# One core, graph attention layer: layer norm, node tables and edge counts made in one stage, unit list and node parts made in the scatter stage

## The chip, the cores and the metric

The kernel runs on one core of a Trainium2 chip. The metric is device microseconds of one launch; lower is better. The core's engines work side by side and meet through semaphores: PE (matrix products), DVE (vector work), ACT (activations and copies), POOL (here fills, small sums and indirect transfers) and SP (here transfers only). DMA engines shared by all of them move the data.

## The reference

6250 nodes and 100,000 edges, 128 features each, 8 heads of 16. Edges are sorted by `dst`; the softmax and the sums run over `src`.

```python
h = jnp.maximum(_layernorm(x), 0.0)
ni, nj = h[src], h[dst]
hidden = ni @ ni_w.T + ni_b + (nj @ nj_w.T + nj_b) + (edge_features @ e_w.T + e_b)
hidden = jnp.where(hidden >= 0, hidden, 0.2 * hidden).reshape(E, 8, 16)
attn_logits = jnp.einsum('ehd,hd->eh', hidden, attn_proj)
attn_scores = segment softmax of attn_logits over src
messages = concat([nj, edge_features]) @ msg_w.T + msg_b
agg = segment_sum(messages * attn_scores, src)
return x + agg @ out_w.T + out_b
```

## The kernel before

The work is a row of stages, each a function; between two of them `t.meet()` (line 86) frees the semaphores and all engines wait for each other. A tile is 128 nodes (NT = 50 tiles, also called buckets), a group is 512 edges (196 groups, J = 4 columns of 128 edges, so 784 edge columns).

`tables` (line 249) loads the ids `src` and `dst` (`meta_i`) and x on SP, the weights on ACT. DVE casts the ids (line 428), PE turns them (line 402), DVE takes the layer norm's statistics (line 433), copies the turned ids out (line 456) and makes from them the bucket number of each edge (`hi_bf`, line 464). Then it runs 25 rounds of two node tiles: DVE normalises (line 491), PE transposes (line 411), ACT takes the ReLU (line 389), PE multiplies by three weight matrices at once (line 417), DVE adds biases and writes `node_a` in SBUF and `bm_out` (lines 498 and 500), and SP stores `bm_out` as the table `t.bm` (line 335). In each round DVE also makes a one-hot of the buckets of 31 edge columns (line 508), laid out column by column, 50 buckets next to each other.

`buckets` (line 521): DVE finds each group's lowest and highest `dst`, PE turns these (lines 580 to 592), PE counts the edges of each bucket by 98 matmuls of ones with the one-hot (line 600), DVE splits `node_a` into three bf16 parts (lines 653 and 655), makes from the counts the first row of each bucket and a list of 256-row units (lines 658 to 694). SP stores the list to DRAM and loads it back in other layouts (lines 706 to 712), and DVE writes `tile_base` (line 696).

`edges` (line 716) is the scatter stage, four buffers deep (R = 4). `staggered` (line 200) writes out each engine's order: in slot v an engine does each step of its list for group v minus the step's lag. Per group: SP loads edge features and a window of `t.bm`; PE transposes the features (line 917) and the one-hot of `dst` (line 925), multiplies (lines 955 and 961), and ranks the edges by bucket (`rank_edges`, lines 933 to 942, reads of the bucket one-hot); ACT copies (lines 890, 895 and 900); DVE makes the `dst` one-hot (line 982), splits the window, finds each edge's place (lines 1003 to 1018) and takes the linear part of the logits (`line`, line 1024); POOL scatters the four columns of rows to `sorted_rows` (line 850). A row buffer is free again when its earlier scatter has landed; ACT (line 899) and DVE (line 1015) wait for that. An alternative branch for unsorted edges exists and does not run here.

After it `logits` (line 1074) reads sorted rows by unit, eight groups deep; `spread_of_logits`, `maxima`, `sums` and `output` follow.

## Time and profile before

| what | us |
|---|---|
| median of 3 runs (2064.42 to 2067.1) | 2065.92 |
| the profiled execution | 2066.32 |
| its span | 2064.5 |
| `tables`, to DVE's first step of the next stage | 147.0 |
| `buckets`, from there to DVE's first step of `edges` | 62.5 |

A profile is one execution. Busy time is how long an engine ran instructions; the idle time before an instruction is put down to what ended it. L with a number is a line of the kernel. The timeline lists instructions by start; the lines view sums those of one line; the windows view gives busy time in a stretch.

### The profile page before, as it was taken

To read this page: it belongs to the slowest core of one execution; us is meant where nothing else is said; L and a number is where in the kernel's file an instruction comes from. 1 tells how busy PE (TensorE), PEld (TensorE's weight loads), DVE (VectorE), ACT (ScalarE), POOL (GpSimd) and SP (SyncE) were. 2 spreads that over 40 slices of the span, in tenths; PEclk is the share of its full clock that TensorE was granted. 3 is DMA by queue.
4 is the path that set the end of the run, shared out by engine and by line. 5 is a ranking of instruction groups with operands and counts; after the bars stand their busy time and mean duration, and the time that the engine had idled before them with its cause. 6 is when DMAs were issued, how large, how long until landed. Compare 5 with 4: busy or idle time off the path is not lost. (4 is left out here: it accounts for less than half of the span.)

```text
span 2064.5 us, 54951 instructions
## 1 busy us (share of the span) xinstructions
PE 1591.0 (77%) x14343; PEld 1278.0 (62%) x14344; DVE 1483.3 (72%) x3764; ACT 793.7 (38%) x1328; POOL 1155.0 (56%) x1711
## 2 busy tenths in 40 slices
PE   0443888888888888888888864888888854888887
PEld 0212666666666666666666654777777744777776
DVE  2984766666666666666666653888888895888887
ACT  0110334434333444443333433766667631222222
POOL 0000577777777777777777773222222214777775
PEclk9996899999999999999999996999999986999999
DMA  3120565555555555555555544666666627777773
GB/s 98 58 69 1 169 192 187 181 185 184 186 187 185 187 181 191 180 186 186 185 187 185 187 142 118 151 153 154 153 155 154 153 72 192 195 194 194 195 195 101
DMA packets 358292, 330.64 MB, mean 160 GB/s; under 512 B 36058, under 2 KB 304668, under 8 KB 358258
## 3 DMA queue, kind: packets, MB, share of 16 engines
q1 hardware_dynamic: 258402, 188.03, 34.4%
q0 software_dynamic: 37632, 112.05, 15.0%
q10 hardware_dynamic: 62224, 30.16, 5.9%
q8 instruction: 15, 0.25, 0.1%
q14 instruction: 19, 0.16, 0.0%
HBM read 208.06 MB, written 122.44 MB: 160 GB/s over the span
## 5 line engine op out<-in xcount | busy, mean ns | idle before, releaser
L850 POOL DMA_INDIRECT sorted_rows<-rows,place x784 | 784.1, 1000 | 250.3 <-issue 167.7
L955 PE MATMUL psum<-w_edge,feat_t 128*128 128x256 f32 x1568 | 477.9, 386 | 0.0
L900 ACT COPY rows<-psum 128x1024 f32<-128x1024 f32 x196 | 198.4, 1012 | 572.9 <-DMA sorted_rows<-rows,place 475.4
L961 PE MATMUL psum<-windows,dst_hot_t 128*128 128x256 bf16 x2352 | 395.5, 276 | 0.0
L1513 PE MATMUL psum<-wm,one_s 128*128 128x136 f32 x1792 | 268.2, 293 | 58.8 <-DVE one_s L1531 29.4
L961 PEld LDWEIGHTS psum<-windows,dst_hot_t 128*128 128x128 bf16 x2352 | 227.2, 97 | 128.1 <-issue 0.6
L1498 POOL TENSOR_TENSOR wm<-msg,wm 128x512 f32<-128x512 f32 x224 | 235.8, 1057 | 116.5 <-ACT wm L1476 60.6
L1513 PEld LDWEIGHTS psum<-wm,one_s 128*128 128x128 f32 x1792 | 225.0, 192 | 101.9 <-issue 99.0
L955 PEld LDWEIGHTS psum<-w_edge,feat_t 128*128 128x128 f32 x1568 | 236.5, 188 | 10.8
L1016 DVE TENSOR_TENSOR place<-place_f,pad_off 128x4 int32<-128x4 f32 x196 | 32.2, 164 | 289.7 <-DMA sorted_rows<-rows,place 288.2
L1172 POOL TENSOR_TENSOR rel_bf<-half,tile_base 128x4 bf16<-128x4 f32 x224 | 44.7, 199 | 317.2 <-DMA half<-sorted_rows 317.2
L1141 PE MATMUL psum<-nodes,one_t 128*128 x1792 | 220.5, 220 | 0.0
L1155 ACT ACTIVATE away<-psum,less_p 128x512 bf16<-128x512 f32 x224 | 153.9, 687 | 157.9 <-PE psum L1123 147.8
L1141 PE MATMUL psum<-node_a,one_t 128*128 x896 | 183.2, 221 | 37.8 <-issue 37.8
L925 PE MATMUL psum<-ident_bf,dst_hot 128*128 128x128 bf16 x784 | 78.1, 222 | 157.1 <-DVE dst_hot L982 157.1
L1144 PE MATMUL psum<-half,ident 128*128 128x128 f32 x896 | 197.6, 302 | 0.0
L1543 DVE TENSOR_TENSOR nodes<-nodes,psum 128x136 f32 x448 | 131.8, 294 | 53.2 <-PE psum L1513 14.9
L925 PEld LDWEIGHTS psum<-ident_bf,dst_hot 128*128 128x128 bf16 x784 | 45.6, 98 | 200.8 <-DVE dst_hot L982 200.6
L1476 ACT ACTIVATE wm<-shared,less_top 128x32 f32 (+1 forms) x224 | 71.9, 321 | 241.1 <-PE psum L1513 240.3
L1161 ACT ACTIVATE one_t<-away,ones 128x512 bf16<-128x512 bf16 x224 | 159.1, 711 | 0.0
L1531 DVE TENSOR_TENSOR one_s<-rel,psum 128x512 f32<-128x512 f32 x224 | 152.4, 681 | 5.0 <-issue 5.0
L917 PE MATMUL psum<-ident,feat 128*128 128x128 f32 x784 | 125.4, 283 | 36.8 <-DMA feat<-in_edge_attr 36.8
(176 smaller groups left out, 2757.0 us busy)
## 6 DMA issues: line engine op xcount, KB each, us to landing
half<-sorted_rows SPq DMA_DIRECT2D x448, 140.0 KB, 2.7
feat<-in_edge_attr SPq DMA_DIRECT2D x195, 256.0 KB
msg<-sorted_rows ACTq DMA_DIRECT2D x224, 128.0 KB, 3.5
msg<-sorted_rows SPq DMA_DIRECT2D x224, 128.0 KB, 3.4
windows<-dst_table SPq DMA_DIRECT2D x196, 128.0 KB, 2.1
sorted_rows<-rows,place POOLq DMA_INDIRECT x784
dst_table<-bm_out SPq DMA_DIRECT2D x50, 128.0 KB, 1.7
out<-node_a SPq DMA_DIRECT2D x12, 256.0 KB
```

Source lines behind the costliest of these rows:

```text
L850: nc.gpsimd.indirect_dma_start(out=t.rows[:, :], out_offset=bass.IndirectOffsetOnAxis(ap=place[:, u, j:j + 1], axis=0), in_=rows[:, u, j * ...
L900: nc.scalar.copy(rows_view(u), prod_view(u)).then_inc(rows_ready[u], 1)
L955: last = nc.tensor.matmul(to, feat_t[:, u % 2, j * P:(j + 1) * P], t.w_edge[:, :], start=True, stop=not near)
L961: last = nc.tensor.matmul(to, dst_hot_t[:, u % 2, j * P:(j + 1) * P], part, start=False, stop=k == 2)
L1141: last = nc.tensor.matmul(to, one_t[:, u, j * P:(j + 1) * P], part, start=k == 0, stop=k == 2 and not on_tensor(u))
L1144: last = nc.tensor.matmul(to, t.ident[:, :], half[:, u, j * H2:j * H2 + D], start=False, stop=True)
L1155: nc.scalar.activation(away[:, u % 2, :], rel_ps[u], ACT.Abs, bias=t.less_p[:, :]).then_inc(away_ready[u], 1)
L1161: nc.scalar.activation(one_t[:, u, :], away[:, u % 2, :], ACT.Relu, bias=t.ones[:, 0:1], scale=-1.0).then_inc(one_t_ready[u], 1)
L1498: nc.gpsimd.tensor_tensor(tiles[:, :, 0:D].rearrange("p j (h d) -> p j h d", d=HD), msg[:, u, :].rearrange("p (j h d) -> p j h d", j=J, d=HD),
L1513: last = nc.tensor.matmul(sum_ps[u][:, (j // K) * WM:(j // K + 1) * WM], one[:, u, j * P:(j + 1) * P], wm[:, u % 4, j * WM:(j + 1) * WM], ...
L1531: v.tensor_tensor(one[:, u, :].rearrange("p (j n) -> p j n", j=J), over(t.rel[:, ds((i * W + u) * J, J)], P), under(lane_ps, J), ALU.is_eq ...
L1543: v.tensor_tensor(acc, acc, sum_ps[u][:, q * WM:(q + 1) * WM], ALU.add).then_inc(added, 1)
```

## The change

`tables` and `buckets` become one stage, in a new order. SP starts the id loads as soon as the two id buffers are filled and loads the first half of x; ACT loads the other half before any weight. DVE works on the ids first, makes the one-hot by 50 compares of all 784 columns with one bucket number each (so bucket by bucket, 784 columns next to each other), and only then takes the statistics of x. PE counts and spreads the groups' bases before the first node tile. In the node loop ACT copies two of the three products out, and DVE adds one bias; the other bias is left for later. Splitting `node_a` (with that bias) and making the unit list go into DVE's order in `edges`: a tile every fourth group, the list once after group 7. SP stores the list before the last four groups' loads and loads it back at the end of `edges`. The ranking reads the bucket-by-bucket one-hot with six matmuls instead of eleven. `logits` holds four head-sum buffers instead of eight.

```diff
-        t.hot = t.shared[:, 0:pl.EC * pl.NT // 2].bitcast(BF16).rearrange(
-            "p (c b) -> p c b", b=pl.NT)
+        words = pl.EC * pl.NT // 2
+        t.hot = t.shared[:, 0:words].bitcast(BF16).rearrange("p (b c) -> p b c", b=pl.NT)
+        t.spare = t.shared[:, words:3 * pl.ST * H]
...
-                sp.wait_ge(cleared, 4)
+                sp.wait_ge(ids_cleared, 2)
...
-                sp.dma_start(xs[:, 0:pl.WHOLE_N, :], t.x[0:pl.WHOLE_N * P, :].rearrange(
+                sp.dma_start(xs[:, 0:x_half, :], t.x[0:x_half * P, :].rearrange(
                     "(t p) f -> p t f", p=P)).then_inc(x_loaded, 16)
-                sp.dma_start(xs[0:pl.REST_N, pl.WHOLE_N, :],
-                             t.x[pl.WHOLE_N * P:pl.N, :]).then_inc(x_loaded, 16)
+                sp.wait_ge(zero_ready, 1)
...
+                act.dma_start(xs[:, x_half:pl.WHOLE_N, :], t.x[x_half * P:pl.WHOLE_N * P, :].rearrange(
+                    "(t p) f -> p t f", p=P)).then_inc(x_loaded, 16)
+                act.wait_ge(x_cleared, 1)
+                act.dma_start(xs[0:pl.REST_N, pl.WHOLE_N, :],
+                              t.x[pl.WHOLE_N * P:pl.N, :]).then_inc(x_loaded, 16)
...
-                def body(i):
-                    for u in range(U):
-                        act.wait_ge(turned[u], i + 1)
-                        wait_used(act, projected[u], i)
-                        nc.scalar.activation(h_t[:, u, :], turn_ps[u],
-                                             ACT.Relu).then_inc(h_ready[u], 1)
-                repeat(act, NT // U, body)
+                def rectify(i, u):
+                    act.wait_ge(turned[u], i + 1)
+                    wait_used(act, projected[u], i)
+                    nc.scalar.activation(h_t[:, u, :], turn_ps[u], ACT.Relu).then_inc(h_ready[u], 1)
+
+                def to_tables(i, u):
+                    act.wait_ge(projected[u], i + 1)
+                    wait_used(act, bm_stored[u], i * 16)
+                    nc.scalar.copy(t.node_a[:, ds((i * U + u) * D, D)], proj_ps[u][:, 0:D])
+                    nc.scalar.copy(bm_out[:, u, 0:D], proj_ps[u][:, D:2 * D]).then_inc(copied[u], 1)
+
+                staggered(act, ROUNDS, [(0, rectify), (1, to_tables)], U)
...
+                pe.wait_ge(hot_ready, 1)
+                n = pl.EC // CH
+                per = max(k for k in range(1, 17) if n % k == 0)
+
+                def count_edges(c, k, last):
+                    return nc.tensor.matmul(hist, t.ones_bf[:, :],
+                                            t.hot[:, :, ds((c * per + k) * CH, CH)],
+                                            start=isinstance(c, int) and c + k == 0, stop=last)
+
+                for k in range(per):
+                    count_edges(0, k, False)
+                with pe.Fori(1, n // per - 1) as c:
+                    for k in range(per):
+                        count_edges(c, k, False)
+                for k in range(per):
+                    last = count_edges(n // per - 1, k, k == per - 1)
+                last.then_inc(counted, 1)
...
+                for b in range(NT):
+                    last = v.tensor_scalar(t.hot[:, b, :], hi_bf[:, :], float(b), None, ALU.is_equal)
+                last.then_inc(hot_ready, 1)
+
+                dve.wait_ge(x_loaded, 48)
...
+                v.tensor_tensor(t.node_bias[:, :], t.node_bias[:, :], bias_in[:, 0, :],
+                                ALU.add).then_inc(weights_scaled, 1)
...
+                def to_table(i, u):
+                    dve.wait_ge(copied[u], i + 1)
+                    v.tensor_tensor(bm_out[:, u, D:2 * D], proj_ps[u][:, 2 * D:3 * D], msg_bias[:, :],
+                                    ALU.add).then_inc(bm_ready[u], 1)
...
+                staggered(dve, ROUNDS, [(0, normalise), (2, to_table)], U)
...
-                chain.then(v.tensor_tensor(t.node_a_rest, t.node_a[:, :],
-                                           high_part(t.node_a[:, :]), ALU.subtract))
-                chain.then(v.tensor_tensor(low_half(t.node_a_rest), t.node_a_rest,
-                                           high_part(t.node_a_rest), ALU.subtract))
...
+                def store_units():
+                    sp.wait_ge(units_found, 1)
+                    with nc.allow_non_contiguous_dma("a few hundred numbers"):
+                        for to, of in ((t.unit_row_d, row_i), (t.unit_bucket_d, bucket_i),
+                                       (t.unit_base_d, base)):
+                            sp.dma_start(to.rearrange("(c p) -> p c", p=P), of[:, :]).then_inc(units_stored, 16)
...
+                    store_units()
...
-                    c0 = (i * R + u) * JN
+                    c0 = (i * R + u) * J
                     wait_next_row(pe, i, u)
-                    nc.tensor.matmul(rank_ps[:, 0:JN], t.before_bf[:, :], hot[:, ds(c0, JN)],
+
+                    def own(first, n):
+                        return t.hot[:, :, ds(c0 + first, n)].rearrange("p b j -> p j b")
+
+                    def to_later(j):
+                        return own(j, 1).to_broadcast([P, J - j, NT])
+
+                    nc.tensor.matmul(rank_ps[:, 0:NT], t.before_bf[:, :], own(0, 1),
+                                     start=True, stop=True)
+                    nc.tensor.matmul(rank_ps[:, NT:JN + NT], t.ones_bf[:, :], to_later(0),
                                      start=True, stop=False)
-                    for j in range(J - 1):
-                        for k in range(j + 1, J):
-                            nc.tensor.matmul(rank_ps[:, k * NT:(k + 1) * NT], t.ones_bf[:, :],
-                                             hot[:, ds(c0 + j * NT, NT)], start=False,
-                                             stop=j == J - 2)
-
-                    for j in range(J):
-                        last = nc.tensor.matmul(rank_ps[:, JN:JN + NT], t.ones_bf[:, :],
-                                                hot[:, ds(c0 + j * NT, NT)],
-                                                start=j == 0, stop=j == J - 1)
+                    nc.tensor.matmul(rank_ps[:, NT:JN], t.before_bf[:, :], own(1, J - 1),
+                                     start=False, stop=False)
+                    for j in range(1, J):
+                        last = nc.tensor.matmul(rank_ps[:, (j + 1) * NT:JN + NT], t.ones_bf[:, :],
+                                                to_later(j), start=False, stop=j == J - 1)
                     last.then_inc(ranked[u], 1)
...
-                    v.tensor_tensor(rank[:, :], rank[:, :], hot[:, ds(col * NT, JN)],
+                    v.tensor_tensor(rank[:, :].rearrange("p (j b) -> p j b", j=J),
+                                    rank[:, :].rearrange("p (j b) -> p j b", j=J),
+                                    t.hot[:, :, ds(col, J)].rearrange("p b j -> p j b"),
...
+                def split_nodes(i):
+                    a = t.node_a[:, ds(i * D, D)]
+                    rest = t.node_a_rest[:, ds(i * D, D)]
+                    v.tensor_tensor(a, a, t.node_bias[:, :], ALU.add).then_inc(node_biased, 1)
+                    dve.wait_ge(node_biased, i + 1)
+                    v.tensor_tensor(rest, a, high_part(a), ALU.subtract).then_inc(rest_ready, 1)
+                    dve.wait_ge(rest_ready, i + 1)
+                    v.tensor_tensor(low_half(rest), rest, high_part(rest),
+                                    ALU.subtract).then_inc(parts_ready, 1)
...
+                def aside(i, u):
+                    if u == R - 1:
+                        split_nodes(i)
+                        if isinstance(i, int) and i == 1:
+                            find_units()
...
-                                              (2, line), (1, find_place)])
+                                              (2, line), (1, find_place), (0, aside)])
...
+                for tile in range(N_IT, NT):
+                    split_nodes(tile)
+                dve.wait_ge(parts_ready, NT)
+                dve.wait_ge(units_loaded, 48)
+                v.tensor_copy(t.tile_base[:, :].rearrange("p (s k) -> p s k", k=K), over(unit_base, K))
...
-        bends = sb("bends", [P, W, J * H])
+        bends = sb("bends", [P, 4, J * H])
...
-                    wait_used(dve, logit_ready[u], i)
-                    v.tensor_reduce(bends[:, u, :], bent[:, u, :].rearrange("p (k d) -> p k d", d=HD),
+                    wait_back(dve, logit_ready, i, u, 4)
+                    v.tensor_reduce(bends[:, u % 4, :], bent[:, u, :].rearrange("p (k d) -> p k d", d=HD),
```

DVE in `tables` before, from the ids to the second node tile (`shared` holds the one-hot, `normed` is a normalised tile):

```order
L464 CAST hi_bf<-hi_i 128x784
L467 TENSOR_TENSOR bias<-bias,bias_in 128x128
...
L486 RECIPROCAL rstd<-std 128x50
L491 TENSOR_SCALAR normed<-nodes,mean_x,rstd 128x128
L508 TENSOR_TENSOR shared<-hi_bf,lane_bf 128x1550
L491 TENSOR_SCALAR normed<-nodes,mean_x,rstd 128x128 x2
L508 TENSOR_TENSOR shared<-hi_bf,lane_bf 128x1550
L498 TENSOR_TENSOR node_a<-psum,bias 128x128
L500 TENSOR_TENSOR bm_out<-psum,bias 128x256
```

And DVE in `tables` of the change, from the ids to the same place (line numbers of the changed kernel):

```order
L523 CAST hi_bf<-hi_i 128x784
L524 TENSOR_REDUCE ends_of<-shared 128x196
L526 TENSOR_REDUCE ends_of<-shared 128x196
L530 TENSOR_SCALAR shared<-hi_bf 128x784 x50
L536 BN_STATS stats<-nodes 128x6 x10
...
L573 RECIPROCAL rstd<-std 128x50
L588 CAST window_base<-psum 1x196
L589 COPY group_row<-psum 1x392
L578 TENSOR_SCALAR normed<-nodes,mean_x,rstd 128x128 x3
L584 TENSOR_TENSOR bm_out<-psum,msg_bias 128x128
```

The one-hot moved ahead of the statistics and out of the loop; the group bases, of the stage of counts before, stand ahead of the first tile.

PE's ranking in a group of `edges`, with the transposes around it, before:

```order
L925 MATMUL psum<-ident_bf,dst_hot 128x128 x4
L933 MATMUL psum<-shared,before_bf 128x200
L937 MATMUL psum<-shared,ones_bf 128x50 x6
L942 MATMUL psum<-shared,ones_bf 128x50 x4
L917 MATMUL psum<-ident,feat 128x128 x4
```

and in the change:

```order
L867 MATMUL psum<-ident_bf,dst_hot 128x128 x4
L882 MATMUL psum<-shared,before_bf 128x50
L884 MATMUL psum<-shared,ones_bf 128x200
L886 MATMUL psum<-shared,before_bf 128x150
L889 MATMUL psum<-shared,ones_bf 128x150
L889 MATMUL psum<-shared,ones_bf 128x100
L889 MATMUL psum<-shared,ones_bf 128x50
L859 MATMUL psum<-ident,feat 128x128 x4
```

The place is the same; eleven matmuls of 700 columns in all became six of 700.

## Rows read from the trace of the kernel before

**Rows 1.** Costliest groups of the page, POOL's scatter: busy us, mean ns, idle before.
```profile
L850 POOL DMA_INDIRECT sorted_rows<-rows,place x784 | 784.1, 1000 | 250.3 <-issue 167.7
```

**Rows 2.** Lines view, 0 to 605.4 us: POOL's scatter and DVE's last step.
```profile
L850 POOL DMA_INDIRECT sorted_rows<-rows,place x291 | 291.7, 1002 | 100.0 <-issue 62.5 <-DVE rows L1024 22.2 <-ACT rows L900 15.2
...
L1024 DVE TENSOR_REDUCE rows<-rows 128x32 f32<-128x512 f32 x76 | 51.6, 679 | 7.2 <-ACT rows L900 7.1
```

**Rows 3.** The waits from 300 to 1200 us: us in total, times, longest.
```profile
DVE place L1016 <- DMA sorted_rows<-rows,place: 268.1, 173, 2.3
```

**Rows 4.** Timeline of DVE's start: start us, us, engine, line, op, [idle before].
```profile
28.57 1.23 DVE L428 CAST meta_f<-meta_i 98x2048 f32<-98x2048 int32 x1 [26.78 <-DMA meta_i<-in_dst]
...
39.11 7.97 DVE L433 BATCH_NORM_STATS2 stats<-nodes 128x6 f32<-128x128 f32 x40 [9.31 <-DMA nodes<-in_x]
```

**Rows 5.** Timeline of the node-table loop: DVE's one-hot in successive rounds.
```profile
66.78 1.77 DVE L508 TENSOR_TENSOR shared<-hi_bf,lane_bf 128x1550 bf16 x1
...
70.03 1.77 DVE L508 TENSOR_TENSOR shared<-hi_bf,lane_bf 128x1550 bf16 x1
```

**Rows 6.** The timeline of the stage of counts, PE.
```profile
153.93 0.81 PE L587 MATMUL psum<-ident,per_group 98*1 98x98 f32 x4 [1.25 <-DVE per_group L639]
...
156.61 19.62 PE L600 MATMUL psum<-shared,ones_bf 128*128 128x400 bf16 x98
```

**Rows 7.** Timeline, rest of the stage of counts and the next start, DVE, SP.
```profile
164.46 7.83 DVE L655 TENSOR_TENSOR nodes<-nodes 128x6400 bf16<-128x6400 f32 x1
...
178.93 0.37 DVE L674 TENSOR_TENSOR pairs<-unit_id,unit_start 128x200 f32<-128x200 f32 x1
...
183.32 0.40 SPq L706 DMA_DIRECT2D unit_row_d<-row_i  x1
...
202.85 0.24 SPq L708 DMA_DIRECT2D unit_row<-unit_row_d  x1
...
209.55 0.19 DVE L975 COPY next_row<-start 128x50 f32<-128x50 f32 x1 [0.77 <-PEq L89]
```

**Rows 8.** Windows: PE, PEld, DVE, ACT, POOL busy, PEclk, DMA share, GB/s.
```profile
24.00:26.00 2.00, 0.00 (x0) 0.00 (x0) 0.00 (x0) 0.00 (x0) 0.00 (x0) 1.00 1.05 293
```

**Rows 9.** Timeline: transposes of the ids; DVE steps of 784 and 128 columns.
```profile
29.95 2.86 PE L402 MATMUL psum<-ident,meta_f 98*128 98x98 f32 x16 [29.95 <-DVE meta_f L428]
...
54.69 0.56 DVE L459 TENSOR_SCALAR pad_off<-src_f 128x784 f32<-128x784 f32 x1
...
58.62 0.22 DVE L476 TENSOR_SCALAR fall<-attn 128x128 f32<-128x128 f32 x1
...
147.62 0.98 DVE L624 TENSOR_TENSOR padded<-dst_f,pad_off 128x784 f32<-128x784 f32 x1
```

**Rows 10.** Lines by form: DVE copies of 392 columns, 16 bytes apart and dense.
```profile
L456 DVE COPY src_f<-psum 128x392 f32<-128x392 f32 x2 | 1.5, 844 | 0.0
...
L643 DVE COPY group_row<-psum 1x392 f32<-1x392 f32 x1 | 0.5, 544 | 0.0
```

**Rows 11.** Timeline of the node-table loop: projection, ReLU, addition, wait for a store.
```profile
69.55 0.82 PE L417 MATMUL psum<-w_node,h_t 128*128 128x384 f32 x2
...
69.75 0.28 ACT L389 ACTIVATE h_t<-psum 128x128 f32<-128x128 f32 x1 [2.09 <-PE psum L411]
...
140.23 0.42 DVE L500 TENSOR_TENSOR bm_out<-psum,bias 128x256 f32<-128x256 f32 x1
...
142.63 0.29 DVE L498 TENSOR_TENSOR node_a<-psum,bias 128x128 f32<-128x128 f32 x1 [1.20 <-DMA dst_table<-bm_out]
```

**Rows 12.** Timeline near the scatter stage's start: DVE's last step, two groups.
```profile
240.15 0.69 DVE L1024 TENSOR_REDUCE rows<-rows 128x32 f32<-128x512 f32 x1 [0.63 <-ACT rows L900]
...
244.34 0.69 DVE L1024 TENSOR_REDUCE rows<-rows 128x32 f32<-128x512 f32 x1 [0.63 <-ACT rows L900]
```

**Rows 13.** The timeline at 602 us: PE's weight loads around the ranking.
```profile
602.56 0.10 PEld L933 LDWEIGHTS psum<-shared,before_bf 128*128 128x128 bf16 x1
...
602.99 0.42 PEld L917 LDWEIGHTS psum<-ident,feat 128*128 128x128 f32 x4
```

427 lines of the change are left out of this document (184 added, 243 removed).

## The prediction

> **What bounds the kernel now.** Read the page's costliest groups first, for the longest stage, the one that scatters the edges' rows into sorted order. The POOL scatter [rows 1] is 784 instructions of 1.00 us with a fixed gap behind each: (784.1 + 250.3) / 784 = 1.32 us apiece, 5.28 us for the four of a group, and almost all its idle time is "issue". So POOL never waits for data there, apart from the stage's opening. The lines view up to 605.4 us [rows 2] shows how far ahead the others are: 291 scatters started are 72.75 groups, while DVE's last step before a scatter (L1024) is done for 76. The waits [rows 3] show why they go no further: 173 times DVE sits until an earlier scatter has landed and its buffer is free, 268.1 / 173 = 1.55 us a group. In that stage about 1.5 us of DVE a group, and a lead of some three groups (about 16 us), cover any extra step of another engine.
>
> Then read the timeline of the first 209.55 us, before that stage opens. There everything is a chain, and each microsecond taken out is one off the end. First the wait for the ids and x [rows 4]: the cast at 28.57 waited 26.78 us for the last id transfer. Then 25 rounds of node tables, DVE-bound: the one-hot of 1.77 us starts every 70.03 - 66.78 = 3.25 us [rows 5]. Then the stage of counts: the count matmuls end at 156.61 + 19.62 = 176.23 [rows 6]; the split of the node table into parts ends at 172.29, under that cover; then the unit list, a store from 183.32 whose landing releases the reload at 202.85, and the scatter stage at 209.55 [rows 7].
>
> **What the change does to that chain**, in microseconds from the start of the span.
>
> *Ids.* They are still issued first on SP, but ACT now issues half of x (24 x 128 rows of 512 bytes, 1.57 MB) at the very start, where it had issued weights. While x was loaded, all DMA engines together moved 293 GB/s, at a busy share above 1 [rows 8]; half of x is 1.57 / 0.293 = 5.4 us of them. I add that to 28.57: ids at 34.0. The Trainium skill's "DMA: Bandwidth & Descriptors", section "Issuing engines are not separate DMA queues", says that queues of several engines run on the same DMA engines and that issuing from another one saves only issue time; it speaks against putting x on ACT's queue beside the ids. By that rule the 5.4 stand and the total is 2021; were the queues independent, the ids would come at 28.6 and the total would be 2016. The waiting rows cannot tell which; my bounds are 28.6 and 39.4 (twice the 5.4).
>
> *Id arithmetic*, now before the statistics of x. The transposes end 29.95 + 2.86 - 28.57 = 4.24 after the cast's start [rows 4, 9]: 38.2. The last copy out of psum takes 0.84 [rows 10]: 39.1. Then six steps like L459, 0.56 each, and four over 784 columns like L624, 0.98 each [rows 9]: 7.3, so 46.4.
>
> *One-hot*, 50 compares of 784 bf16 columns by constants instead of 25 of 1550 and a remainder. The trace has no such compare. L459 does the same on f32 in 0.56, L476 takes 0.22 for 128 columns [rows 9]: 0.52 ns a column and 0.15 fixed. Each column now moves half the bytes, so I halve the first: 0.15 + 0.20 = 0.36, times 50 is 17.9, to 64.3. Bounds: 50 x 0.22 = 11 and 50 x 0.56 = 28.
>
> *Counts.* PE counts at once, 98 matmuls as before, 19.6 [rows 6]: 83.9. Meanwhile DVE does the statistics of 50 tiles, 7.97 / 40 = 0.20 each [rows 4], and some 20 small steps of 0.22 to 0.3: 15, hidden. Then the group bases, 156.61 - 153.93 = 2.7 from transposes to spread [rows 6]: 86.6. The PE queue holds them between the counts and the first node tile, so this wait is new: the node loop cannot begin before.
>
> *Node loop.* DVE loses the 1.77, and of the two additions per tile (0.29 and 0.42) keeps one of 128 columns; ACT gains two copies out of psum per tile. What bounds a round is then the loop through one buffer. ACT must see the previous store landed, copies twice (0.28 each, as its ReLU), DVE adds (0.29), and the store must land: the addition that ended at 140.65 was seen landed at 142.63, 1.98 later [rows 11]. Sum 0.56 + 0.29 + 1.98 = 2.83 for the two tiles of a round. 25 rounds are 70.8, plus 1 to drain: 158.4. Bounds: 3.25 as now [rows 5], and 0.82 + 0.56 + 0.29 = 1.67 with PE's projection in place of the store.
>
> *Tail on DVE.* The count chain took 178.93 - 176.23 = 2.7 [rows 6, 7]; the edge-offset step is another 0.98, six scalings about 0.25 each, one small maximum 0.3: 5.4, to 163.8. The next stage opens 0.8 after the last step, as now (DVE's 0.77 idle there) [rows 7]: 164.6.
>
> The stage thus opens 209.6 - 164.6 = 45.0 earlier. The store and reload of the unit list, 183.32 to 209, are not made faster; they go under the scatter.
>
> **What the scatter stage takes on, and why I price it at nothing.** Every fourth group DVE splits one node tile, three chained steps of some 0.33: 0.25 a group against the 1.55 it waits. Once, after group 7, it makes the unit list, 183.32 - 178.93 = 4.4. By then DVE's slot of 4.19 [rows 12] against POOL's 5.28 has given a lead of about 7 x 1.09 = 7.6, more than 4.4 + 1.0. SP puts the three stores in front of the last four feature and window loads. They took 202.85 - 183.32 = 19.5, and those loads are issued some three groups before use, 16, with POOL's own lead of 16 behind: covered. The final parts and the reload lie under POOL's last three groups. PE's ranking goes from eleven matmuls to six, 700 columns both times. They took 602.99 - 602.56 = 0.43 [rows 13]. The new reads step 1568 bytes from column to column; the nearest rows for a step are DVE's copy written every 16 bytes, 0.84, against 0.54 for a dense one of as many columns [rows 10], 0.77 ns a column more. On 700 columns that is 0.54, to PE's 4.19 slot: 4.7, still under 5.28. Logits: fewer buffers for the head sums, none waited for (the reader is one slot behind). Nothing.
>
> **Sum:** 2066.3 (the profiled execution, 0.4 above the median of 2065.92) - 45.0 = 2021.3; against the median 2021.
>
> **Rivals.**
> *B, the store is not in the loop's path* (the landing is hidden, or the copies overlap). A round then takes about 2.2, between 1.67 and 2.83; the loop is 55, 16 less: 2005. For it: today only one wait in the loop names the store. Against: today's round is longer than 1.98, so it had no need to.
> *C, the cover is thinner than I read it.* The unit list stalls POOL at group 7, or the last loads come late behind the 19.5 of stores: up to 15 back, 2036. With the upper bounds of ids and one-hot (5.4 + 10) instead, 2036 too.
> *D, slower: the ranking makes PE the bound of the scatter stage.* The place is the six matmuls that read the bucket-major one-hot. Everything else in PE's slot is 4.19 - 0.43 = 3.76. PE takes the stage over once the ranking needs more than 5.28 - 3.76 = 1.52, or 2.2 ns a column; the gain of 45.0 is lost at 45.0 / 196 = 0.23 more, 2.5 ns. At 3.3 ns (eight cycles of 2.4 GHz) the slot is 6.09, and the time 2021 + 0.81 x 196 = 2180. The Trainium skill's "SBUF — State Buffer", section "Door 1: The DMA port swizzle", notes that each access in a new 16-byte line pays a penalty, bf16 being free up to a step of 8, and gives no price; here every column would pay. No run here shows it for a moving matmul operand. The 0.77 ns of the nearest row is a third of what is needed.
> *E, no gain:* the node loop stays at 3.25 and the ids, one-hot and scatter all come at their worst (10.5 + 5.4 + 10 + 15 = 41 of the 45): within 0.2%.
>
> **How the numbers follow.** My own case 0.50 (2009 to 2036 with the bounds of ids and one-hot), B 0.25, C 0.17, D 0.05, E 0.03. A measurement of this kernel tells about 0.2% (4 us) from no change. A, B and C are all faster: 0.92; same 0.03; slower 0.05. The range reaches from below B, 1998, to above C, 2044.
>
> **What would show it.** Right: the first POOL scatter some 45 earlier; the id cast at about 34; 50 compares of about 0.36; a node round of about 2.8 with ACT waiting for the store; POOL's gap of 0.30 unchanged, and a scatter stage of the same length. Wrong: POOL waiting for DVE or ACT between 240 and 1200, PE never waiting for DVE's one-hot in the scatter stage (D), a round near 2.2 (B), or ids later than 40.

## The result: 27 us faster, where 45 were forecast

The changed kernel takes 2038.14 us (median), the kernel before, run beside it, 2065.17. The ratio is 0.987, 95% interval 0.9858 to 0.9882. The forecast was 2021 with a range of 1998 to 2044: the sign holds and the time lies in the range, 17 us above the forecast.

The two profiled executions (span 2064.5 before, 2036.6 after) differ by 27.9, which the traces split as follows.

| stretch | before | after | difference |
|---|---|---|---|
| start to POOL's first scatter | 225.08 | 167.59 | -57.5 |
| first scatter to the end of the last | 1022.8 | 1045.8 | +23.0 |
| last scatter to DVE's first step of the logits | 21.7 | 22.9 | +1.2 |
| from there to the last such step | 413.4 | 412.4 | -0.9 |
| from there to DVE's first addition of the sums | 49.8 | 49.4 | -0.5 |
| sums and output, to the end | 331.8 | 338.6 | +6.8 |

So the tables gave 12.5 more than forecast, the scatter stage took back 23 that were priced at nothing, and the sums, whose code the change does not touch, took 6.8.

**The tables.** The first fence is the timeline of DVE, the second that of PE (start us, us, engine, line, operation, idle before).

```profile
30.65 1.23 DVE L504 CAST meta_f<-meta_i 98x2048 f32<-98x2048 int32 x1 [28.86 <-DMA meta_i<-in_dst]
...
42.75 13.74 DVE L530 TENSOR_SCALAR shared<-hi_bf 128x784 bf16<-128x784 bf16 x50
56.37 10.12 DVE L536 BATCH_NORM_STATS2 stats<-nodes 128x6 f32<-128x128 f32 x50
```

```profile
56.55 18.05 PE L458 MATMUL psum<-shared,ones_bf 128*128 128x400 bf16 x98 [12.57 <-DVE shared L530]
...
76.45 0.44 PE L486 MATMUL psum<-ident,normed 128*128 128x128 f32 x2
```

The cast waits for the ids until 30.65 (28.57 before [rows 4]); the fifty compares take 13.74 / 50 = 0.275 us each; PE counts right behind them and then starts the first node tile at 76.45. The statistics lie under the counts.

The node loop, from the timeline of a round and the waits of 80 to 144 us (us in total, times, longest):

```profile
83.48 0.27 ACT L426 COPY node_a<-psum 128x128 f32 x1 [1.03 <-DMA dst_table<-bm_out]
...
83.94 0.29 DVE L584 TENSOR_TENSOR bm_out<-psum,msg_bias 128x128 f32<-128x128 f32 x1 [1.04 <-ACT bm_out L427]
...
86.26 0.27 ACT L426 COPY node_a<-psum 128x128 f32 x1 [1.03 <-DMA dst_table<-bm_out]
...
86.72 0.29 DVE L584 TENSOR_TENSOR bm_out<-psum,msg_bias 128x128 f32<-128x128 f32 x1 [1.05 <-ACT bm_out L427]
```

```profile
ACT node_a L426 <- DMA dst_table<-bm_out: 30.8, 44, 1.0
```

A round takes 86.26 - 83.48 = 2.78 us (3.25 before [rows 5]), and in it ACT waits for the landed store, as the forecast had it. The last row of this stage in DVE's timeline, and the first of the next:

```profile
150.72 0.21 DVE L618 TENSOR_TENSOR unit_start<-ends,units 128x50 f32<-128x50 f32 x1
152.14 0.19 DVE L921 COPY shared<-start 128x50 f32<-128x50 f32 x1 [1.20 <-PEq L89]
```

The scatter stage opens at 152.14 (209.55 before [rows 7]; 164.6 was forecast).

**The scatter stage.** The page's group of POOL's scatter, and the waits of 300 to 1140 us:

```profile
L790 POOL DMA_INDIRECT sorted_rows<-rows,place x784 | 798.7, 1019 | 258.4 <-issue 196.1
```

```profile
DVE place L964 <- DMA sorted_rows<-rows,place: 137.8, 104, 2.6
...
PE psum L867 <- DVE dst_hot L928: 18.9, 30, 1.3
```

Against [rows 1], the scatters themselves are 798.7 - 784.1 = 14.6 us longer and POOL's idle time grew by 8.1. DVE waits for a landed scatter 104 times, 137.8 us; in the same window of the kernel before it waited 161 times, 249.5 us ([rows 3] has a longer window).

What lengthens a scatter shows in the timeline at 174 us, DVE and POOL together:

```profile
174.09 0.68 DVE L928 TENSOR_TENSOR dst_hot<-dst_rel,lane_bf 128x512 bf16<-128x512 bf16 x1
174.20 1.42 POOL L790 DMA_INDIRECT sorted_rows<-rows,place  x1 [0.30 <-issue]
174.69 0.42 DVE L935 TENSOR_TENSOR windows<-windows 128x256 f32<-128x256 f32 x1
175.14 0.45 DVE L940 TENSOR_TENSOR windows<-windows 128x256 bf16<-128x256 f32 x1
...
175.92 0.97 POOL L790 DMA_INDIRECT sorted_rows<-rows,place  x1 [0.30 <-issue]
```

An undisturbed scatter takes 0.97. The one at 174.20 took 1.42 and ended 0.85 after DVE's one-hot (174.09 + 0.68 = 174.77). It also ended 0.03 after L940 and 0.51 after L935, but these two follow the one-hot without a gap, and 77 scatters end so after all three. Which of the three holds them shows in a later kernel, whose two window steps are short (the window split on 8 columns, below):

```profile
607.48 0.69 DVE L928 TENSOR_TENSOR dst_hot<-dst_rel,lane_bf 128x512 bf16<-128x512 bf16 x1 [0.32 <-issue]
607.60 1.41 POOL L790 DMA_INDIRECT sorted_rows<-rows,place  x1 [0.31 <-issue]
...
608.28 0.17 DVE L940 TENSOR_TENSOR windows<-windows 128x8 bf16<-128x8 f32 x1
```

There L940 is over 0.56 before the scatter's end, and the scatter takes as long as before and again ends 0.84 after the one-hot. So a scatter has one point, 0.84 before its end and 0.97 - 0.84 = 0.13 after its start, at which it waits until such a step is done. Of the 171 scatters of the change that are longer than 1.03 us, 77 end 0.84 or 0.85 after a one-hot (L928), 37 the same time after L935, 21 end 0.82 or 0.83 after L940, 25 end 0.85 or 0.86 after the product of rank and one-hot (L955), and 9 follow a step of the node split. All of these are DVE operations with both inputs in SBUF. The step must have begun first: of those that began at least 0.045 us before a scatter and ran for 0.19 or more after its start, all 166 held it up; of the 99 that began later and ran as long, 3 did. The scatters' time beyond 0.97 apiece goes, before and after, to the one-hot (15.6 and 19.2 us), the window's two steps (5.2 and 8.3), the product (0.1 and 6.7) and the node split (0 and 0.9).

The kernel before had the same: of its 136 scatters above 1.03 us, 86 end 0.84 or 0.85 after the one-hot and 46 the same time after the first window step.

```profile
609.09 0.69 DVE L982 TENSOR_TENSOR dst_hot<-dst_rel,lane_bf 128x512 bf16<-128x512 bf16 x1
609.33 1.29 POOL L850 DMA_INDIRECT sorted_rows<-rows,place  x1 [0.30 <-issue]
```

But there DVE met POOL at the same phase in every iteration of four groups (groups 64 to 183), and only three of the sixteen scatters were held up, always the same ones.

The Trainium skill's "SBUF — State Buffer", section "Who interferes with whom", says that a DVE instruction with two SBUF inputs contends with a GpSimd instruction that reads SBUF, and that the order of issue decides which of the two blocks the other. By that rule the scatter waits for the rest of a step that began before it, and the trace agrees (0.45 us for the scatter at 174.20, which came 0.11 after the one-hot had begun).

**The cover that was missing.** PE's ranking, in PE's timeline of a group:

```profile
605.07 0.25 PE L882 MATMUL psum<-shared,before_bf 128*128 x1
605.14 0.54 PE L884 MATMUL psum<-shared,ones_bf 128*128 x1
605.51 0.45 PE L886 MATMUL psum<-shared,before_bf 128*128 x1
605.78 0.73 PE L889 MATMUL psum<-shared,ones_bf 128*128 x3
606.33 0.62 PE L859 MATMUL psum<-ident,feat 128*128 128x128 f32 x4
```

It takes 606.33 - 605.07 = 1.26 us, for 700 columns 1.8 ns each; before, it was 0.43 [rows 13]. PE's slot is 5.09 (the next ranking starts at 610.16), nearly POOL's own 5.3, so PE waits for DVE's one-hot only 30 times above. DVE's lead over POOL, from the end of its last step for a group to that group's first scatter, was 8.8 us at group 7 before; it is 2.5 at group 5, and then the unit list comes. POOL's and SP's timelines at the two places where POOL runs dry:

```profile
198.47 0.97 POOL L790 DMA_INDIRECT sorted_rows<-rows,place  x1 [0.30 <-issue]
201.78 1.02 POOL L790 DMA_INDIRECT sorted_rows<-rows,place  x1 [2.34 <-DVE rows L1012]
...
1175.77 1.00 POOL L790 DMA_INDIRECT sorted_rows<-rows,place  x1 [5.67 <-DVE rows L1012]
...
1182.22 1.01 POOL L790 DMA_INDIRECT sorted_rows<-rows,place  x1 [1.18 <-DVE rows L1012]
```

```profile
1148.55 0.39 SPq L727 DMA_DIRECT2D unit_row_d<-row_i  x1
...
1153.41 0.85 SPq L743 DMA_DIRECT2D feat<-in_edge_attr  x1
1171.70 0.34 SPq L720 DMA_DIRECT2D windows<-dst_table  x1
```

At 201.78 POOL has waited 2.04 more than its 0.30, for the unit list on DVE. From 1154.3 to 1171.7 SP waits for loads that stand behind the three unit stores, and POOL then idles 5.37 and 0.88 more than 0.30. By then its lead was 11 us, as it was before. The loss is not the same in every profile: in the nine kernels below that keep these stores as they are, POOL idles 0.5 to 7.6 us more there, and SP waits 11 to 20 us.

**The sums.** DVE's waits for "issue" in the loop of the sums, 1740 to 1980 us, first before, then after:

```profile
DVE one_s L1531 <- issue: 4.2, 21, 0.2
```

```profile
DVE one_s L1525 <- issue: 6.4, 21, 0.3
DVE nodes L1537 <- issue: 3.9, 22, 0.2
```

The same code, the same data; each turn of the loop costs 0.1 us more at its start and 0.18 in its middle, and a turn of eight groups takes 11.02 us in place of 10.80; the 28 turns make 6 of the 6.8 us.

### The profile page after: what moved, and what is told of

It is laid out like the page before. It is cut to its first block and busy times, and to the rows that moved or that the text cites. A ratio compares the mean times of both kernels' runs of the same rounds, so it can differ in the third digit from the quotient of the medians.

```text
span 2036.6 us, 53306 instructions
## 1 busy us (share of the span) xinstructions
PE 1748.0 (86%) x13363; PEld 1341.7 (66%) x13364; DVE 1510.7 (74%) x3883; ACT 818.4 (40%) x1429; POOL 1169.5 (57%) x1711
## 5 line engine op out<-in xcount | busy, mean ns | idle before, releaser
L790 POOL DMA_INDIRECT sorted_rows<-rows,place x784 | 798.7, 1019 | 258.4 <-issue 196.1
L1012 DVE TENSOR_REDUCE rows<-rows 128x32 f32<-128x512 f32 x196 | 133.5, 681 | 60.9 <-ACT rows L842 60.9
L832 ACT COPY feat_t<-psum 128x512 f32<-128x512 f32 x196 | 114.7, 585 | 129.9 <-PE psum L859 129.2
L1197 DVE SCALAR_TENSOR_TENSOR bent<-psum,attn 128x512 f32<-128x512 f32 x224 | 152.6, 682 | 0.0
```

Source lines behind the costliest of these rows:

```text
L790: nc.gpsimd.indirect_dma_start(out=t.rows[:, :], out_offset=bass.IndirectOffsetOnAxis(ap=place[:, u, j:j + 1], axis=0), in_=rows[:, u, j * ...
L1197: v.scalar_tensor_tensor(bent[:, u, :].rearrange("p (j d) -> p j d", d=D), hid_ps[u].rearrange("p (j d) -> p j d", d=D), 0.0, under(t.bend ...
```

## The experiments

Each changes one thing of the changed kernel, unless it says otherwise. The ratio is to the kernel before on the same chip (the changed kernel: 0.987, 0.9858 to 0.9882). The stage is from the first scatter to the end of the last, the mean that of the scatters (busy time by count). Stage and mean are read from one profiled execution, the time is the median of four. The four executions of the change lie within 1.6 us, but those of some kernels up to 11 us apart: the ranking with the bucket outside took 2043.4 to 2054.4, and its profile is of the slowest; the 65 idle steps took 2022.3 to 2031.4, and their profile is of the fastest. So a few us of a stage, or some 10 ns of a mean, can belong to the execution and not to the kernel.

| run | time | ratio, interval | stage | mean, ns |
|---|---|---|---|---|
| before | | | 1022.8 | 1000 |
| the change | 2038.1 | 0.987 (0.9858 to 0.9882) | 1045.8 | 1019 |
| ranking, bucket outside | 2047.4 | 0.9913 (0.9896 to 0.9929) | 1060.4 | 1038 |
| DVE's product, bucket outside | 2036.6 | 0.9863 (0.9847 to 0.988) | 1042.1 | 1021 |
| unit list in rows | 2034.9 | 0.9853 (0.9836 to 0.9869) | 1045.5 | 1026 |
| all of x on SP | 2033.8 | 0.9867 (0.9844 to 0.989) | 1046.3 | 1022 |
| five node buffers | 2015.3 | 0.9758 (0.9742 to 0.9774) | 1039.6 | 1017 |
| the same body, two buffers | 2031.2 | 0.9832 (0.9815 to 0.9848) | 1039.7 | 1016 |
| no node parts in the stage | 2049.7 | 0.9925 (0.9908 to 0.9941) | 1035.9 | 1008 |
| window split on 8 columns | 2017.9 | 0.977 (0.9754 to 0.9786) | 1023.8 | 998 |
| four parts together | 2002.6 | 0.9701 (0.9684 to 0.9717) | 1034.3 | 1015 |
| f32 windows, faster ranking | 2041.8 | 0.989 (0.9873 to 0.9906) | 1050.8 | 1029 |
| 65 idle DVE steps ahead | 2026.8 | 0.9831 (0.9813 to 0.9849) | 1036.0 | 1013 |
| table's parts made by POOL | 2000.1 | 0.9698 (0.9682 to 0.9714) | 1019.9 | 996 |

### Is it the ranking?

```diff
-                        return t.hot[:, :, ds(c0 + first, n)].rearrange("p b j -> p j b")
+                        return t.hot[:, :, ds(c0 + first, n)]
...
-                    nc.tensor.matmul(rank_ps[:, NT:JN + NT], t.ones_bf[:, :], to_later(0),
+                    nc.tensor.matmul(by_bucket[:, :, 1:J + 1], t.ones_bf[:, :], to_later(0),
```

> Edit: the six ranking matmuls take the same columns with the bucket outside and the edge column inside, so that up to four neighbouring (or one repeated) one-hot columns of 2 bytes are read before the next step of 1568 bytes: 300 long steps a group in place of 700. In the changed kernel the ranking takes 1.26 us a group (605.07 to 606.33), and PE's slot is 5.09. Theory A (the long steps make PE as slow as POOL, so DVE and ACT lose their lead, and DVE's work then meets POOL's scatters in another phase): the ranking falls to 0.4 to 0.6, PE's slot to 4.2 to 4.5, POOL's mean scatter from 1019 ns back to about 1000, the stall at the unit list goes; 13 to 17 us less, 2021 to 2025. Theory B (POOL's longer scatters come from DVE's own strided product, whatever PE does): PE falls alike, the mean stays above 1010 ns, 2 to 6 us less. Theory C (the ranking is slow because its weights alternate and a column is repeated, not because of the step): the ranking stays at 1.2 and the time at 2038.

PE's timeline of a group, and the page's scatter group:

```profile
605.76 0.25 PE L883 MATMUL psum<-shared,before_bf 128*128 x1
605.84 0.29 PE L885 MATMUL psum<-shared,ones_bf 128*128 x1
...
606.34 0.62 PE L860 MATMUL psum<-ident,feat 128*128 128x128 f32 x4
```

```profile
L791 POOL DMA_INDIRECT sorted_rows<-rows,place x784 | 814.1, 1038 | 257.4 <-issue 207.3
```

The ranking falls from 1.26 to 0.58, so C is out: it is the long step that costs, 1.8 ns a column, and columns that lie together or repeat are nearly free. The Trainium skill's "SBUF — State Buffer", section "Door 1: The DMA port swizzle", says that each access in a new 16-byte line pays a penalty; measured here, a column at a step of 1568 bytes takes 1.8 ns, where one beside its neighbour takes 0.43 / 700 us = 0.6 ns. But A is out as well. PE's slot falls to 4.4, DVE has its lead of 11 us by group 16, and the time is 9 us longer, not 13 to 17 shorter: the scatters' mean rises to 1038 ns. A slower PE was not what made the scatters long. B fits the mean, but not the time; the trace has the product hold 56 scatters here, for 15.0 us, and the one-hot 117, for 28.8. None of the three had the time rise.

### Is it DVE's product?

```diff
-                                    t.hot[:, :, ds(col, J)].rearrange("p b j -> p j b"),
+                                    t.hot[:, :, ds(col, J)],
```

> Edit: only DVE's product of rank and one-hot goes bucket by bucket, so that it reads four neighbouring one-hot columns before a step; PE's ranking stays as in the changed kernel. The product takes 0.52 us now, 0.37 before the change. Theory A: the product gets shorter, the stage does not: 2035 to 2038, POOL's mean scatter 1015 to 1019 ns. Theory B: the 8.8 us of scatter time beyond 0.973 that end with DVE's steps of the place (sum, product, reduction, place, ids) go away, the mean is about 1008 ns, 2029.

The product still takes 0.52 us in this order, so the edit did not do what it was for. The mean stays at 1021 and the interval covers that of the change: the run does not tell A from B.

### The unit stores

```diff
-                nc.gpsimd.iota(unit_id[:, :], [[P, C]], base=0, channel_multiplier=1,
+                nc.gpsimd.iota(unit_id[:, :], [[1, C]], base=0, channel_multiplier=C,
...
-                            sp.dma_start(to.rearrange("(c p) -> p c", p=P), of[:, :]).then_inc(units_stored, 16)
+                            sp.dma_start(to.rearrange("(p c) -> p c", c=C), of[:, :]).then_inc(units_stored, 16)
```

> Edit: unit 4p + c instead of p + 128c lies on partition p, so each of the three stores of the unit list writes 16 contiguous bytes a partition instead of four single words 512 bytes apart. In the changed kernel the feature and window loads behind the stores let SP wait from 1154.3 to 1171.7, and POOL idles 5.67 + 1.18 us at 1175 to 1182. Theory A (the many 4-byte pieces occupy the queue for about 18 us, more than POOL's lead of 11): the wait falls to about 5, POOL idles 0.3, 6 us less: 2032. Theory B (the delay is of three stores and their completion, not of their pieces): the wait stays near 18 and the time at 2038.

SP's timeline behind the stores:

```profile
1159.23 0.43 SPq L727 DMA_DIRECT2D unit_base_d<-base  x1
...
1163.16 0.43 SPq L743 DMA_DIRECT2D feat<-in_edge_attr  x1
1167.84 0.34 SPq L720 DMA_DIRECT2D windows<-dst_table  x1
```

SP now waits from 1163.6 to 1167.8, about what it does anywhere in the stage, and POOL's idle time at the end is 0.30 a scatter. So A: it was the 4-byte pieces. The scatters' mean happened to be higher in this run (1026), so that the profiled stage is as long as that of the change; the gain of 6 is read from the gaps of this pair of profiles, the medians give 3 with intervals that overlap.

### Half of x beside the ids

```diff
-                act.dma_start(xs[:, x_half:pl.WHOLE_N, :], t.x[x_half * P:pl.WHOLE_N * P, :].rearrange(
-                    "(t p) f -> p t f", p=P)).then_inc(x_loaded, 16)
...
+                sp.dma_start(xs[:, x_half:pl.WHOLE_N, :], t.x[x_half * P:pl.WHOLE_N * P, :].rearrange(
+                    "(t p) f -> p t f", p=P)).then_inc(x_loaded, 16)
```

> Edit: all of x is loaded by SP behind the ids, ACT loads weights alone, as before the change. The id cast came at 28.57 before and at 30.65 in the changed kernel. Theory A (half of x shares the DMA engines with the ids, and takes 2.1 us from them; x itself is not needed before 56): the cast at 28.6, every later step and the end 2 us earlier, 2036. Theory B (the 2.1 have another cause, as the order of the id loads or their later issue): the cast stays at 30.6, 2038. Theory C (x then lands after the one-hot and holds up the statistics): the statistics start after 57, later than now, and nothing is gained or some is lost.

DVE's timeline:

```profile
26.04 1.23 DVE L504 CAST meta_f<-meta_i 98x2048 f32<-98x2048 int32 x1 [24.25 <-DMA meta_i<-in_dst]
```

The cast comes 4.6 earlier, twice what A said, the first scatter at 163.30 in place of 167.59, and the statistics still follow the one-hot at once (51.76), so C is out. Half of x costs the ids 30.65 - 26.04 = 4.6 us: transfers of two issuing queues do share the engines, as the forecast took it (5.4). The rule that it named for this (the Trainium skill's "DMA: Bandwidth & Descriptors", section "Issuing engines are not separate DMA queues") agrees with these 4.6. The profiled executions differ by 4.9 us (2033.6 for 2038.4) and the medians by 4.3, but one of the other three executions took 2042.4, and so the ratio's interval covers that of the change. What made that one longer is in no trace.

### The store in the node loop

```diff
+    U = 10
...
-        bm_out = sb("bm_out", [P, U, 2 * D])
+        BUFS = 5
+        bm_out = t.spare[:, 0:BUFS * 2 * D].rearrange("p (u f) -> p u f", u=BUFS)
...
-                    wait_used(act, bm_stored[u], i * 16)
+                    wait_used(act, bm_stored[(u - BUFS) % U], (i + 1) * 16 if u >= BUFS else i * 16)
```

> Edit: in the node loop the stored tile has five buffers in place of two, in a body of ten tiles in place of two (PSUM, normalised tiles and ReLU outputs keep two). A round of two tiles takes 2.75 us in the changed kernel, and ACT waits for a landed store in nearly each. Theory A (the landing of the store is in the loop's path, as the prediction had it): the waits go, a pair of tiles takes 1.7 to 2.2, the scatter stage opens 14 to 26 us earlier, 2012 to 2024. Theory B (the loop turns of the two-tile body, 0.3 us each on DVE, are what costs): a pair takes about 2.4, and the next kernel, with the same body and two buffers, gains as much. Theory C (another engine takes the store's place at once): less than 5 us.

ACT's waits of 80 to 130 us:

```profile
ACT node_a L428 <- PE psum L494: 12.3, 28, 0.6
```

The second kernel is the same with `BUFS = 2`:

> Edit: the same body of ten tiles as the kernel with five buffers, but two buffers. Theory A: a pair of tiles stays at 2.7 to 2.8, ACT waits for the store as now, 2035 to 2038. Theory B: about 2.4, 8 us less. In the stage of the sums, whose code is that of the kernel before and which takes 6 us more in the changed kernel, with DVE idle for issue 0.30 us at each turn of the loop and 0.17 in the middle of it: if that comes from where DVE's code lies, this kernel, with more DVE instructions ahead of it, shows other values than 0.30 and 0.17; if it comes from data or buffers, the same.

With five buffers no wait for a store is left, a pair of tiles takes 2.23 us (from the first addition at 78.47 to the last at 132.98), and the scatter stage opens 12.7 earlier. With two buffers in the same body a pair takes 2.80 and the stage opens no earlier (155.16). So A, and not the loop's turns: the landing is worth 0.57 a round. Both kernels also lose the extra time in the sums (332.6 and 333.5 to the end, against 338.6), and their scatter stage is 6 us shorter, 4 to 5 of it POOL's idle time at the unit stores; the second gains its 7 us by these two alone. Both have 65 DVE instructions more ahead of these loops.

### The node parts in every fourth group

```diff
                     if u == R - 1:
-                        split_nodes(i)
                         if isinstance(i, int) and i == 1:
                             find_units()
...
+                split_all()
                 by_kind(dve, program)
```

> Edit: the split of the node tables into parts is taken out of every fourth group of the scatter stage and done in three steps over the whole table ahead of it. It costs some 22 us there, so read the stage from its first to its last scatter: 1022.8 us in the kernel before at a mean scatter of 998 ns, 1045.8 at 1017 in the changed one, 1060 at 1037 with the faster ranking. Theory D (the three more steps every fourth group take DVE out of step with POOL; before, each scatter of four groups met the same DVE step every time, and only four in sixteen were held up): scatters meet DVE at a fixed phase again, the mean falls to about 1000 and the stage to about 1025 to 1030 (the unit list still stalls it once by 2 and the unit stores by 6). Theory E (it is the slower ranking, or any other new length in DVE's steps, and the phase then falls by chance): the mean stays above 1012.

```profile
L790 POOL DMA_INDIRECT sorted_rows<-rows,place x784 | 790.3, 1008 | 279.2 <-issue 193.6
```

(The idle time holds the 21 us of the three steps ahead of the stage.) The mean falls from 1019 to 1008, more than half of the way, and the stage by 10 to 1035.9. In groups 64 to 183 the second scatter of a group is never held up now, and the third mostly is in three groups of four, as in the kernel before; but now and then the first or the last is too. The split's own steps had held 9 scatters, 0.9 us; the rest of the 8.4 is that the other steps meet fewer. D holds for about half of the scatters' extra time; the rest stays.

### The window's two steps

```diff
-                    v.tensor_tensor(window_rest[:, u, :], window[:, u, :],
-                                    high_part(window[:, u, :]), ALU.subtract).then_inc(window_split[u], 1)
+                    v.tensor_tensor(window_rest[:, u, 0:8], window[:, u, 0:8],
+                                    high_part(window[:, u, 0:8]), ALU.subtract).then_inc(window_split[u], 1)
```

> Edit: the two steps that split a window of the destination table into parts work on 8 of 256 columns, and PE takes the window's high part three times (the parts of the table left out of the sum). In the changed kernel 100 of the 162 scatters longer than 1.05 us end with the second of these steps, and 22.6 of the 34 us that all scatters take beyond 0.973 apiece are theirs. Theory D (POOL's scatter and these steps get in each other's way; how much, is a matter of phase): the mean scatter falls to 0.98 to 0.99, the stage by 20 to 27 us, 2011 to 2018. Theory F (a scatter is longer for reasons of its own, as its queue of descriptors, and only coincides with DVE): the mean stays at 1010 to 1020, the time near 2036.

```profile
L790 POOL DMA_INDIRECT sorted_rows<-rows,place x784 | 782.2, 998 | 253.9 <-issue 202.1
```

D, though by 21 ns and not 30 to 40: 69 scatters above 1.03 us are left of 171, and 39 of them end 0.84 or 0.85 after a one-hot, 25 0.85 to 0.87 after the product. So these steps do lengthen scatters: in the change they held 58, for 8.3 of the 16.5 us that are gone here. The expectation counted too many as theirs, since it took the 77 that end 0.03 after the second step for its own; those are the one-hot's, after which 39 end now. The next kernel shows that this is not the whole of it:

```diff
-                            for k, part in enumerate(parts):
-                                last = nc.tensor.matmul(to, dst_hot_t[:, u % 2, j * P:(j + 1) * P], part,
-                                                        start=False, stop=k == 2)
+                            last = nc.tensor.matmul(to, dst_hot_t[:, u % 2, j * P:(j + 1) * P],
+                                                    window[:, u, :], start=False, stop=True)
...
-                        staggered(dve, N_IT, [(0, one_hot), (0, split_window), (0, split_rest),
-                                              (2, line), (1, find_place), (0, aside)])
+                        staggered(dve, N_IT, [(0, one_hot), (2, line), (1, find_place), (0, aside)])
```

> Edit: on the changed kernel with the faster ranking (bucket outside), PE multiplies the window of the destination table as f32, one matmul in place of three of bf16 parts, so that DVE's two steps that split the window are not needed at all; nothing is left out. Four such matmuls of 256 f32 columns cost PE about 4 x (0.43 - 0.35) = 0.3 us a group, so a slot of 4.4 + 0.3 = 4.7. Theory D (collisions with these steps lengthen POOL's scatters): the mean scatter 980 to 990 ns where the faster ranking alone had 1037, the stage 1012 to 1022, 2005 to 2014. Theory F: mean 1010 or more, 2038 or more. Rival G: the f32 matmul takes more than 0.6 (a slot above 5.3), PE bounds the stage, 2060 or more.

```profile
L791 POOL DMA_INDIRECT sorted_rows<-rows,place x784 | 806.9, 1029 | 255.9 <-issue 199.8
```

PE's slot is 4.76, as expected, and the window's steps are gone; yet the mean is 1029. Of 169 scatters above 1.03, 85 now end 0.84 or 0.85 after a one-hot and 78 0.85 or 0.86 after the product. In both kernels with a fast ranking (PE's slot 4.4 and 4.76) the scatters are longest, in those with PE at 5.08 they lie between 996 and 1026. So the amount of DVE work with two SBUF inputs (2.07 us a group before, 2.46 after, 2.45 with the faster ranking, 1.59 here) does not set the cost alone; the phase at which it meets POOL does, that is, which steps are already running when a scatter starts. What sets the phase, once DVE has its lead and waits for landed scatters, was not separated further.

### Where DVE's code lies

```diff
                 v.memset(eps[:, :], LN_EPS)
+                for k in range(65):
+                    v.memset(unused[:, k:k + 1], 0.0)
```

> Edit: 65 DVE steps that write one unused column each, at the start, where DVE waits 28 us for the ids anyway. DVE then has as many instructions ahead of the sums as the kernels with the body of ten tiles. If the stage of the sums depends on where DVE's loop lies in its code: idle for issue 0.20 at the loop's turn and nothing in its middle, from the first sum to the end 332 to 334 us in place of 338.6, the time 2032 to 2034. If it depends on what ran ahead of it, its data or its buffers: 338 as in the changed kernel, 2038.

DVE's waits for issue in the sums, 1740 to 1980 us, and the scatter group:

```profile
DVE one_s L1528 <- issue: 4.4, 22, 0.2
```

```profile
L793 POOL DMA_INDIRECT sorted_rows<-rows,place x784 | 793.9, 1013 | 253.7 <-issue 196.3
```

Sixty-five steps that do nothing, at a time when DVE waits for the ids, make the kernel 11 us faster by the medians, 8 by the ratios (0.9831 for 0.987). The sums are back at 332.4 and their middle wait is gone, as expected; that the scatter stage would be 10 shorter (1036.0) as well was not. Half of the 10 is POOL's idle time at the unit stores and half the scatters; since this profile is 4.5 us below the kernel's median, how much of it is due to the idle steps stays open. DVE's wait for issue at the turn of the scatter loop (before its one-hot) is 7.2 us there where it was 12.8 (300 to 1140 us, 39 and 40 times), and the scatters' mean is 1013.

### Putting the parts together

The five buffers, x on SP and the unit list in rows are those above; the fourth part is

```diff
+                find_units()
                 dve.wait_ge(rows_cleared, 1)
...
                         split_nodes(i)
-                        if isinstance(i, int) and i == 1:
-                            find_units()
```

> Edit: four independent parts together on the changed kernel: five buffers for the stored node tile, all of x on SP, the unit list stored in rows of 16 bytes, and made by DVE at the opening of the scatter stage (where it waits some 4 us for POOL's clearing of the rows) in place of after the seventh group. If their gains add: 22.8 for the buffers (2038.1 to 2015.3), 4.3 for x, 5.4 to 6.3 for POOL's idle time at the end, 2.0 for that at the unit list: 2003 to 2006; the gaps of POOL all 0.30, the scatters' mean still 1015 to 1025 ns. Rival: the lead of three groups is not there at the opening, so the unit list delays the first scatter by its 4 us, and x that lands later delays the statistics: 2010 or more.

It reached 2002.6. POOL's gaps are 0.30 from the first scatter to the last, the stage opens at 137.46, the sums take 331.1, the logits 406.8 in place of 412.4 (for which no cause was sought). One part more:

```diff
+                        nc.gpsimd.tensor_tensor(rest, table, high_part(table), ALU.subtract).then_inc(bm_split[u], 1)
+                        pool.wait_ge(bm_split[u], i + 1)
+                        nc.gpsimd.tensor_tensor(low_half(rest), rest, high_part(rest),
+                                                ALU.subtract).then_inc(bm_parted[u], 1)
...
+                    sp.dma_start(window_rest[:, u, :], t.bm_rest[ds(base, P), :]).then_inc(window_loaded[u], 16)
```

> Edit: on the kernel with the four parts (2002.6 us), the table's split into bf16 parts moves from DVE in the scatter stage to POOL in the node loop: POOL makes the two lower parts of each stored tile, they are stored as a second table, and a second load brings them beside each window. DVE's two steps a group are gone and PE's matmuls and its slot of 5.08 are as in the changed kernel; nothing is left out. 25 DVE steps on an unused column, at the start, keep DVE's code for the sums where the kernel with the four parts has it. Theory D: as with the split on 8 columns, where PE's slot was also 5.08, the mean scatter is about 995 ns or less, in place of 1016, and the stage about 1015 to 1020 in place of 1034; the node loop, bound by POOL's two steps (1.06 us for 512 f32 columns in the sums, so some 1.1 to 1.2 a tile), takes 2.3 to 2.7 a pair in place of 2.25: 0 to 11 more. Together 1982 to 1998. Theory H (in the kernel with f32 windows the same two steps were gone and the mean was 1027, held up by DVE's other steps with a bf16 operand: what the removed ones don't block, the next do): mean 1010 to 1030, no gain, 2003 to 2020.

```profile
L814 POOL DMA_INDIRECT sorted_rows<-rows,place x784 | 781.1, 996 | 254.8 <-issue 211.9
```

The mean is 996 and the stage 1019.9, 14 shorter and below that of the kernel before: D at this PE slot. But the first scatter is 4.6 later (a pair of tiles takes 2.46) and the logits take 413.5, 6.7 more than in the kernel with four parts. In all, 2000.1 us, where 1982 to 1998 were expected, and 0.9698 against 0.9701: the two kernels cannot be told apart. Either is 3% faster than the kernel before, and 1.7% faster than the change.

## Why the prediction was right, and where its steps failed

*The chain of the tables* held in every link, with sizes a little high. Ids at 30.65, not 34.0: half of x costs 4.6 (5.4 forecast), but without it they would come at 26.04 and not at 28.57. 0.75 of that is SP's start, which now waits for two clears and not four (its first issue at 2.66, 3.41 before); the other 1.8 stay open. Id arithmetic 42.75 - 30.65 = 12.1 (12.4). One-hot 13.74 (17.9): 0.275 us a compare, in the lower part of the bounds. Counts 18.05 (19.6). Bases 1.85 (2.7). Node loop 69.9 from PE's first tile to DVE's last addition (71.8), with a round of 2.78 (2.83) and the store's landing in it; its own number for rival B, 2.2 without the landing, is what five buffers gave. Tail and opening 5.8 (6.2). Together 152.14 for 164.6, 12.5 better than forecast, of which 3.4 are the ids and 4.2 the one-hot.

*What the scatter stage takes on* is the part that failed, and in it three steps.

1. The split of a node tile was set against the 1.55 us that DVE waits in a group, and DVE's product of rank and one-hot, which the new order lengthens from 0.37 to 0.52, was not priced at all. That wait covers DVE's own time; it does not cover what DVE's steps do to POOL. The step "0.25 a group against the 1.55 it waits" should have asked what DVE's steps do to a scatter that starts while they run. It cost 14.6 us in the scatters: 6.6 by the product, 0.9 by the split's own steps, and the rest because the one-hot and the window's steps meet more scatters than before. The experiment without the node parts gives back 8.4 (798.7 - 790.3).
2. The ranking was priced from DVE's copy, 0.77 ns a column; it took 1.26 - 0.43 = 0.83 us more in place of 0.54, so a slot of 5.09 in place of 4.7. Rival D asked for 2.2 ns a column to take the stage over; at 1.8 it did not, by 0.2 us a group. What the rival did bring was a lead that grows slowly: 2.5 us at group 5 where the text had 7.6 after seven groups. Hence the 2.0 at the unit list (C, in part).
3. The stores' 19.5 us were set against 16 and 16. The lead was 11 (before as well: with 72.75 groups started and 76 done [rows 2], the last one done is 2.25 groups, 12 us, from its first scatter), and POOL lost 6.3, waiting for DVE at 1175.77, one of the forecast's own signs of being wrong. C named this with up to 15.

*The sums* do not occur in the forecast, and cost 6.8. Nothing in the change's text or in its order shows that; it goes with the number of DVE instructions ahead of the loop, since 65 idle ones take it away. Which place in the code costs it was not found.

So the sign and the range were right for the reason given, the chain of the tables; the forecast's 45 came out as 57.5 less 23 and 6.8 for reasons of which only the smaller ones (unit list, stores) were among the rivals. That the time still lies in the range is in part luck: without the 12.5 us that the tables gave beyond the forecast it would be 2050.6, above the range's 2044.

## What to carry to other kernels

Where one engine issues descriptors or works out of SBUF as the bound, "the other engine has idle time" is not enough to price extra work there at nothing: look whether the bounding engine's own instructions get longer, and which of the other's steps are already running when they start. Where several steps follow each other without a gap, a fixed distance to one is a fixed distance to all; a kernel in which one of them is shorter tells which it is. A lead in microseconds, read at the group where the extra work falls, is the cover, not the lead of the steady state and not the idle time. Of a moved data layout price the reader that steps through it by a test of its own; one dimension's order in the access pattern can halve it, as it did here (1.26 to 0.58 us), and still not help the total.

## What the runs showed that was not expected

- Sixty-five DVE steps that do nothing made the kernel 11 us faster by the medians (2026.8 for 2038.1), 8 by the ratios: DVE's loop of the sums waits 0.2 us for issue at its turn in the kernel before and in the three that have 65 more DVE instructions ahead of it than the changed kernel, 0.3 there and 0.17 more in its middle in the changed kernel itself; from the first addition to the end takes 332 to 334 us in the ones and 338.6 in the other.
- A scatter on POOL is held up at one point, 0.13 us after its start, by a DVE step with two SBUF inputs that began before it, and ends about 0.84 us after that step, up to 0.5 us late (the longest took 1.48 in place of 0.97). Of the steps that began less than 0.045 us before the scatter or after its start, 3 of 99 did.
- A faster PE in a stage that POOL bounds made it slower: 2047.4 for 2038.1.
- Three stores of 512 words in pieces of 4 bytes kept the loads behind them waiting for 17 us (11 to 20 in the other kernels); the same words in rows of 16 bytes, for 4.
